# Two descriptors of 6,912 bytes for each row of x in place of one of 13,824

### Which function is being tuned?

```python
interactions = jnp.einsum('bfd,bgd->bfg', embeddings, embeddings)   # (2048, 27, 27)
flat_interactions = interactions[:, _TRIU_I, _TRIU_J]               # 351 pairs, k=1
flat_embeddings = embeddings.reshape(B, -1)                         # 3456 numbers
return jnp.concatenate([flat_embeddings, flat_interactions], axis=1)
```

### Which lines change?

Each load of a whole tile and each store of a tile is issued with a limit of 6,912 bytes for a descriptor, so that a row of 13,824 bytes becomes two descriptors. The two halves of tile 0 are loaded as before.

```diff
+PIECE = 6912
...
             def load(t):
-                sp.dma_start(tile_x[t % slots][:], rows(x, t)).then_inc(x_loaded[t % slots], 16)
+                sp.dma_start(tile_x[t % slots][:], rows(x, t),
+                             max_dma_last_dim=PIECE).then_inc(x_loaded[t % slots], 16)
...
                 dst = rows(out, t)[:, 0:flat].rearrange("p (f d) -> p f d", f=feats)
-                sp.dma_start(dst, tile_x[t % slots][:]).then_inc(x_stored[t % slots], 16)
+                sp.dma_start(dst, tile_x[t % slots][:], max_dma_last_dim=PIECE).then_inc(x_stored[t % slots], 16)
```

### Where does the old version spend its time?

The page is one execution under the profiler, slowest core; times in us unless marked ns, Lnnn a source line. Parts: engine busy times, 40 slices in busy tenths (PEclk is TensorE's granted clock), DMA queues, the critical chain, the costliest instruction groups (busy, mean ns, idle before and its releaser), DMA issues.

```text
span 154.2 us, 5655 instructions
## 1 busy us (share of the span) xinstructions
PE 127.6 (83%) x2584; PEld 117.5 (76%) x2584; DVE 73.6 (48%) x178; ACT 70.1 (45%) x153; POOL 3.7 (2%) x10
## 2 busy tenths in 40 slices
PE   0399999869979995989979998999899989853850
PEld 0398999859869985979869897988789979753840
DVE  4044746444654663455455563646356373740320
ACT  3045366427471565345562654554633737332310
POOL 1000000000002000000001000000001000000010
PEclk9999999999999999999999999999999999998576
DMA  5999999999999999999999999999999999998305
GB/s 151 445 416 445 417 438 410 441 410 431 420 420 373 401 430 394 421 416 424 423 427 423 419 416 429 420 423 420 413 420 424 409 394 417 427 410 355 146 25 187
DMA packets 5543, 59.85 MB, mean 388 GB/s; under 512 B 592, under 2 KB 592, under 8 KB 1552
## 3 DMA queue, kind: packets, MB, share of 16 engines
q1 hardware_dynamic: 4752, 56.63, 88.3%
q0 software_dynamic: 768, 2.88, 4.8%
HBM read 28.31 MB, written 31.19 MB: 386 GB/s over the span
## 4 chain that ended last, share of the span: by engine, by line
PE 73%; issue 9%; DMA 7%; ACT 5%; DVE 2%; SPq 1%; POOLq 0%; DVEq 0%
PE gram_ps L170 36%; PE tr_ps L156 29%; PE tr_ps L183 9%; DMA tile_x<-in_x_dram 7%; ACT gram L222 2%; DVE pairs L239 2%; ACT gram L217 1%; ACT xT L208 1%; SPq L109 1%; POOLq L42 0%; DVEq L42 0%; DVEq L232 0%; POOLq L81 0%
## 5 line engine op out<-in xcount | busy, mean ns | idle before, releaser
L170 PE MATMUL gram_ps<-xT 128*53 128x52 f32 x2048 | 59.0, 214 | 7.6 <-issue 7.5
L170 PEld LDWEIGHTS gram_ps<-xT 128*53 128x53 f32 x2048 | 54.0, 129 | 13.6 <-issue 11.3
L156 PE MATMUL tr_ps<-ident,tile_x 128*128 128x128 f32 x432 | 56.9, 285 | 8.8 <-DMA tile_x<-in_x_dram 6.5
L156 PEld LDWEIGHTS tr_ps<-ident,tile_x 128*128 128x128 f32 x432 | 49.2, 146 | 11.1 <-issue 9.0
L208 ACT COPY xT<-tr_ps 128x512 f32<-128x512 f32 x64 | 39.2, 638 | 37.5 <-PE tr_ps L156 37.0
L208 DVE COPY xT<-tr_ps 128x384 f32<-128x384 f32 x64 | 34.4, 557 | 38.7 <-PE tr_ps L156 36.5
L217 ACT COPY gram<-gram_ps 117x416 f32<-117x416 f32 x16 | 8.1, 506 | 29.0 <-PE gram_ps L170 29.0
L183 PE MATMUL tr_ps<-ident,gram 117*128 117x117 f32 x104 | 15.7, 314 | 4.4 <-ACT xT L208 2.2
L217 DVE COPY gram<-gram_ps 117x416 f32<-117x416 f32 x16 | 9.5, 592 | 20.6 <-PE gram_ps L170 20.6
L222 DVE COPY gram<-gram_ps 26x416 f32<-26x416 f32 x32 | 18.7, 584 | 0.8
L183 PEld LDWEIGHTS tr_ps<-ident,gram 117*128 117x128 f32 x104 | 14.3, 212 | 5.8 <-issue 4.6
(11 more groups left out here) (1 smaller groups left out, 0.1 us busy)
## 6 DMA issues: line engine op xcount, KB each, us to landing
out_dram<-tile_x SPq DMA_DIRECT2D x16, 1728.0 KB, 47.8
tile_x<-in_x_dram SPq DMA_DIRECT2D x15, 1728.0 KB, 23.6
out_dram<-pairs POOLq DMA_DIRECT2D x4, 702.0 KB, 13.5
tile_x<-in_x_dram SPq DMA_DIRECT2D x1, 896.0 KB, 5.4
tile_x<-in_x_dram SPq DMA_DIRECT2D x1, 832.0 KB, 6.9
```

Source lines behind the costliest of these rows:

```text
L156: last = nc.tensor.transpose(tr_ps[fill % 2][:, half, f - f0, :], tile_x[t % slots][:, f, :], ident[:])
L170: last = nc.tensor.matmul(gram_ps[u][HALF_ROW * h:HALF_ROW * h + half_rows, q, 0:half_cols], two.rearrange("p b f -> p (b f)")[:, 1:HALF * ...
```

### How fast was the old version?

| what | us |
|---|---|
| median of 3 runs (lowest to highest) | 155.71 (154.54 to 158.93) |
| the profiled execution's own time | 156.05 |
| span of its trace | 154.2 |
| TensorE matmuls busy (share of the span) | 127.6 (83%) |
| TensorE weight loads busy, beside the matmuls | 117.5 (76%) |
| VectorE busy | 73.6 (48%) |
| ScalarE busy | 70.1 (45%) |
| first loads (two halves of tile 0), issue to landing | 5.4 and 6.9 |
| other 15 loads of x, median, issue to landing | 23.6 |
| 16 stores of x, median, issue to landing | 47.8 |
| 4 stores of pairs, median, issue to landing | 13.5 |

### What did the forecast say?

The prediction took TensorE to set the end, nearly in balance with the DMA engines. From 155.7 us it took 3.7 us of shorter code waits and added 0 for the stores: 152.0 us, range 147.0 to 156.5.

### Faster or slower?

Change in run time: +0.52%.

The changed kernel takes 155.94 us (median of 20 runs, 155.7 to 156.5), the kernel before 155.44 us (20 runs, 154.11 to 158.93). The ratio is 1.0052, 95% interval 1.0029 to 1.0075: half a per cent slower. The ratio compares runs in the faster state alone; three runs of the kernel before, over 1.5% above its fastest, are left out of it. The runs of the changed kernel lie within 0.8 us of each other, those of the kernel before within 4.8.

What follows compares the result with a forecast made beforehand.

Steps and rivals of the forecast that it cites:

- an added packet costs about 10 ns: Loads and stores of x: 248 added packets for each engine at an estimated 10 ns each, 2.5 us of DMA time.
- the stores of x would end near 142 us in place of 140: End of the kernel: the stores of x still end ahead of the last pairs, so 0 on the path.
- roughly 10 us: After 140 us: time in which the DMA engines stand mostly idle while TensorE finishes, taken as room for added DMA time.
- the waits for code would shrink by a third: TensorE's "issue" stretches, 11.3 us: code packets get their turn behind x pieces half as long, saving 3.7 us.
- The rival: DMA engines: at 80 ns per added packet they need 20 us more, ending near 165 us; slower was given 0.13.
- the term put at nothing: End of the kernel: the x stores' later end, near 142 us in place of 140, counted as 0 on the path.
- the term that was to gain: TensorE's "issue" stretches: a third of 11.3 us taken off, 3.7 us.

### Why was the prediction wrong?

The forecast was 152.0 us, 3.7 us faster; the kernel became 0.5 us slower. The main cause of the measured outcome: one DMA engine ends the last store of x 8 us later than the fastest of the 16, and the added packets move that end from 149.8 to 151.9 us, past the moment at which the last pairs come. Its share of the pairs then waits: 15 engines report the end of the last pairs at 151.4 to 151.7 us (in the kernel before all 16 at 153.4 to 153.7), and this one at 153.9. The end follows this engine instead of TensorE. With the last tile's store of x taken out of the changed kernel the time fell to 152.94 us; taken out of the kernel before, it changed nothing (154.99 against 154.97 us).

- **That an added packet costs about 10 ns, 2.5 us for each engine.** Right for this step: 10.9 ns and 2.7 us. It is no constant: the next doubling, to four pieces for a row (161.64 us), cost 18 ns for a packet.
- **That the stores of x would end near 142 us in place of 140, so that nothing of it lies on the path.** This is the step that failed. It took the fall of the mean DMA share after 140 us for the end of the stores, and the rest, "roughly 10 us", for slack. A mean of 0.40 over 14 us says nothing about the last engine. In the kernel before, the share from 148 to 149 us was 0.07, about one engine of 16 at work; its last packet of x ended at 149.3 us (reported at 149.8), and the first packet of the last pairs began at 150.7. The slack was 1.4 us and not 10. The added 2.1 us and TensorE's lead of 1.8 us cross there: the pairs come earlier, the engine is free later.
- **That the waits for code would shrink by a third, 3.7 us.** The direction was right and the size too large: TensorE's "issue" waits went from 11.3 to 9.1 us, and from 10.7 to 9.1 with the last store of x left out of both kernels. 1.7 us of the 11.3 end 4.6 us after a packet of code and stayed 1.7 in every run, which speaks for another reason; the others all end 1.2 to 1.5 us after one, as the prediction read them. With the last store of x left out of both kernels the changed one is 2.05 us faster; the clock can have a part in that, as it made 1.0 of the 2.4 us between the two profiled executions. Why the waits shrank was only argued, and with only the stores in two pieces (155.85 us) they did not shrink where the argument put it; that stays open.
- **That the DMA engines would make the kernel slower only at a far higher price of a packet; 80 ns was named, with an end near 165 us.** By the same 10 us of slack the limit would have been 40 ns (10 us over 248 packets), and it fell with that slack: 11 ns were enough to use up what was there. The rival had the right mechanism, the DMA engines, at the wrong threshold.

That 155.94 us lies inside the stated range of 147.0 to 156.5 is no merit of the sum: the term put at nothing used up the term that was to gain.

The runs also bear out the new limit by their spread: the changed kernel's 20 times lie within 0.8 us, those of the kernel before within 4.8. TensorE's waits vary from run to run, and an engine that moves a fixed list of packets behind them does not. This last is a reading of the spread, and no run was made for it; that the changed kernel without its last store of x again spread over 2.0 us in only four runs agrees with it.

The Trainium skill, "Perfetto Trace Analysis", section "Identifying the Most-Contended Engine", says that 16 engines make the occupancy of the DMA misleading, and that page's section "What "DMA-bound" means" names specific DMA engines as a thing that a kernel can be bound on. The trace agrees: a share of 0.07, 0.06 and 0.02 of the DMA engines is busy in the windows of the last 3.3 us of the changed kernel's span, and it sets the end.

### What carries over to other kernels?

Read the slack of the DMA engines from their last one, not from their mean: look for a tail in which the share is near 1/16, and for the last of the 16 reports of a store. Where the compute path and the DMA engines end within a microsecond or two of each other, a change that speeds the one at a small cost to the other can gain nothing; take some traffic out of the end for a test, and the hidden gain shows. Rows of 13,824 bytes in one descriptor were the cheaper way for the DMA engines here: halving them cost 11 ns for each added packet, halving again 18 ns.

### What did the runs show of the hardware?

- The 16 DMA engines drift apart: the store of tile 14 ended between 137.3 and 145.4 us in the kernel before, that of tile 15 between 141.4 and 149.8. Why one of them is the slowest was not tried.
- Packets of 3,456 bytes are not free: with the same bytes moved, the x queue took 148.0 us of each engine's time, against 138.9 with 6,912 bytes and 136.2 with 13,824.
- Beside full DMA engines (a share of 1.00 to 1.02 from 10 to 140 us) eleven waits of TensorE in the kernel before, 9.6 us in all, end 1.2 to 1.5 us after the end of a 16 KB packet of the instruction queue. That they are waits for the code in it is inferred from this regularity.
- TensorE's granted clock fell to 0.50, which is 1.2 GHz, before the end in both kernels, after idle stretches of 2.5 to 2.8 us. In the kernel before it fell between 140 and 142 us (0.85 in that window), in the changed one between 136 and 138 us (0.83), where the last 49 products took 2.42 us in place of 1.43. The kernel before without its last store had 2.41 us for these products as well, so the early fall does not need the change.
